# Context keys, probabilities and values as fp16 pairs in a two-loop decoder layer

## The diff under test

Weights `wk` are split into fp16 halves in the preparation. In the first loop every batch's context is loaded, its largest magnitude is found (a reduction on VectorE, a spreading transpose on TensorE, a second reduction), it is scaled by a power of two and split into two fp16 halves (high part on ScalarE, low part on VectorE), and is stored with its two scales to DRAM. The second loop loads these halves, makes the key projection from three fp16 products and the context transposes from two fp16 products each. The transposed probabilities and the values of self-attention are also split: ScalarE writes the high part, VectorE the low part, and the value product is three fp16 products. In the second loop the final products (`tail`) move from the transposes' banks to the key projection's bank, the feed-forward moves one iteration later, and the order of work is rewritten on every engine in both loops.

```diff
--- before.py
+++ after.py
...
+PROB_UP = 2.0 ** 14
+C_UP = 2.0 ** 14
+K_UP = 14.0 * float(np.log(2.0))
+CXW = 2 * E + 4
...
-        probt = sb("probt", [P, 8, NG * P])
+        probt = sb("probt", [P, 2, 8, NG * P], FP16)
...
+            def load_ctx(b):
+                if counts(b):
+                    sp.wait_ge(s_clo, b)
+                sp.sem_inc(s_passed_sp, 1)
+                sp.dma_start(cx[:, :], d["ctx"][bass.ds(b, 1), :, :].rearrange("o p e -> (o p) e")).then_inc(s_cx, 16)
+
+            def store_ctx(b):
+                sp.wait_ge(s_cdown, 2 * b + 2)
+                sp.sem_inc(s_passed_sp, 1)
+                sp.wait_ge(s_clo, b + 1)
+                sp.sem_inc(s_passed_sp, 1)
+                sp.dma_start(cx_dram[bass.ds(b, 1), :, :].rearrange("o p e -> (o p) e"), cx_all[:, :]).then_inc(s_cst, 16)
...
-                nc.scalar.copy(probt[:, k, :], scores[:, 2 + k % 2, :]).then_inc(s_pte, 1)
+                nc.scalar.activation(probt[:, 0, k, :], scores[:, 2 + k % 2, :], ACT.Copy, scale=PROB_UP).then_inc(s_phi, 1)
...
+                nc.scalar.activation(v_next[:, 0, :], scores[:, 0, 256:512], ACT.Copy, scale=V_DOWN).then_inc(s_vhi, 1)
 
             def v_move(c):
                 if counts(2 * c):
                     act.wait_ge(s_av, 2 * c)
-                act.wait_ge(s_vnext, c + 1)
-                nc.scalar.copy(v[:, :], v_next[:, :]).then_inc(s_v, 1)
+                act.wait_ge(s_vlo, c + 1)
+                nc.scalar.copy(v[:, :, :], v_next[:, :, :]).then_inc(s_v, 1)
...
+            def ctx_high(b):
+                if counts(16 * b):
+                    act.wait_ge(s_cst, 16 * b)
+                act.wait_ge(s_cup, b + 1)
+                nc.scalar.activation(cx_all[:, 0:E], cx[:, :], ACT.Identity, scale=cup[:, 0:1]).then_inc(s_chi, 1)
...
+            def prob_low(c, k):
+                dve.wait_ge(s_phi, 8 * c + k + 1)
+                nc.vector.scalar_tensor_tensor(probt[:, 1, k, :], scores[:, 2 + k % 2, :], PROB_UP, probt[:, 0, k, :], ALU.mult,
+                                               ALU.subtract).then_inc(s_plo, 1)
+
+            def v_low(i):
+                if counts(i + 1):
+                    dve.wait_ge(s_vhi, i + 1)
+                nc.vector.scalar_tensor_tensor(v_next[:, 1, :], scores[:, 0, 256:512], V_DOWN, v_next[:, 0, :], ALU.mult,
+                                               ALU.subtract).then_inc(s_vlo, 1)
...
+            def ctx_max(b):
+                dve.wait_ge(s_cx, 16 * (b + 1))
+                nc.vector.tensor_reduce(cmax[:, :], cx[:, :], AX.X, ALU.max, apply_absolute_value=True).then_inc(s_cmax, 1)
+
+            def ctx_all(b):
+                dve.wait_ge(s_spread, b + 1)
+                nc.vector.tensor_reduce(call[:, :], acc[3][:, NN * P:NN * P + P], AX.X, ALU.max).then_inc(s_call, 1)
+
+            def ctx_power(b):
+                dve.wait_ge(s_call, b + 1)
+                nc.vector.tensor_scalar(cpow[:, :].bitcast(I32), call[:, :].bitcast(I32), 0x7F800000, None,
+                                        ALU.bitwise_and).then_inc(s_cpow, 1)
+
+            def ctx_down(b):
+                if counts(16 * b):
+                    dve.wait_ge(s_cst, 16 * b)
+                dve.wait_ge(s_cpow, b + 1)
+                nc.vector.tensor_scalar(cdown, cpow[:, :], P_LEAST, 1.0 / C_UP, ALU.max, ALU.mult).then_inc(s_cdown, 1)
+
+            def ctx_up(b):
+                dve.wait_ge(s_cdown, 2 * b + 1)
+                nc.vector.tensor_scalar(kscale, cdown, shared["scale_k"][:, 0:1], None, ALU.mult).then_inc(s_cdown, 1)
+                nc.vector.reciprocal(cup[:, :], cdown).then_inc(s_cup, 1)
+
+            def ctx_low(b):
+                dve.wait_ge(s_chi, b + 1)
+                nc.vector.scalar_tensor_tensor(cx_all[:, E:2 * E], cx[:, :], cup[:, 0:1], cx_all[:, 0:E], ALU.mult,
+                                               ALU.subtract).then_inc(s_clo, 1)
...
+            def spread_max(b):
+                if counts(2 * b):
+                    pe.wait_ge(s_qka, 2 * b)
+                pe.wait_ge(s_cmax, b + 1)
+                nc.tensor.transpose(acc[3][:, NN * P:NN * P + P], cmax[:, 0:1].to_broadcast([P, P]), id32[:, :]).then_inc(s_spread, 1)
...
-                    pe.wait_ge(s_pte, 8 * c + k - 1)
+                    pe.wait_ge(s_plo, 8 * c + k - 1)
...
-                pe.wait_ge(s_pte, 8 * e + 4 * n + 4)
-                for j in range(NJ):
-                    k = NJ * n + j
-                    last = nc.tensor.matmul(acc[2 + n][DH * j:DH * j + DH, :], v[:, k * DH:(k + 1) * DH], probt[:, k, :],
-                                            start=True, stop=True)
+                else:
+                    pe.wait_ge(s_call, batches if isinstance(e, int) and e + 3 > batches else e + 3)
+                pe.wait_ge(s_plo, 8 * e + 4 * n + 4)
+                for a, w in ((0, 0), (1, 0), (0, 1)):
+                    for j in range(NJ):
+                        k = NJ * n + j
+                        last = nc.tensor.matmul(acc[2 + n][DH * j:DH * j + DH, :], v[:, a, k * DH:(k + 1) * DH], probt[:, w, k, :],
+                                                start=(a == 0 and w == 0), stop=(w == 1))
...
-        tail = bt
+        tail = [bk[:, h, :] for h in range(2)]
...
-                if counts(4 * kb):
-                    sp.wait_ge(S["k_full"], 4 * kb)
+                if counts(kb):
+                    sp.wait_ge(S["kinv_ready"], kb)
+                    sp.sem_inc(S["passed_sp"], 1)
+                    sp.wait_ge(S["cxt_full"], 2 * kb)
                 sp.sem_inc(S["passed_sp"], 1)
-                sp.dma_start(cx[:, :], rows(d["ctx"], kb)).then_inc(S["cx_loaded"], 16)
+                sp.dma_start(cx_all[:, :], rows(cx_dram, kb)).then_inc(S["cx_loaded"], 16)
 
...
+            def key_bias(b, j):
+                dve.wait_ge(S["k_top"], 4 * b + j + 1)
+                nc.vector.tensor_scalar(kbias[:, j:j + 1], kneg[:, j:j + 1], kscale, K_UP, ALU.mult, ALU.add).then_inc(S["k_max"], 1)
...
+                    if counts(2 * b - 2):
+                        pe.wait_ge(S["xt_ready"], 2 * b - 2)
                 if counts(4 * b + j):
                     pe.wait_ge(S["k_exp"], 4 * b + j)
+                cols = slice(j * P, (j + 1) * P)
                 for h in range(2):
-                    last = nc.tensor.matmul(bk[:, h, :], wk[:, j * P:(j + 1) * P], cx[:, h * BANK:(h + 1) * BANK],
-                                            start=True, stop=True)
+                    half = slice(h * BANK, (h + 1) * BANK)
+                    nc.tensor.matmul(bk[:, h, :], wk_hi[:, cols], cx_hi[:, half], start=True, stop=False)
+                    nc.tensor.matmul(bk[:, h, :], wk_lo[:, cols], cx_hi[:, half], start=False, stop=False)
+                    last = nc.tensor.matmul(bk[:, h, :], wk_hi[:, cols], cx_lo[:, half], start=False, stop=True)
                 last.then_inc(S["k_full"], 1)
 
...
-            def context_transpose(b, g, x):
+            def context_transpose(b, g):
                 if g == 0:
                     pe.wait_ge(S["cx_loaded"], 16 * (b + 1))
                 if g:
                     pe.wait_ge(S["cxt_out"], 2 * b + 1)
-                elif x:
-                    if counts(8 * b):
-                        pe.wait_ge(S["kt_out"], 8 * b)
+                elif counts(8 * b):
+                    pe.wait_ge(S["kt_out"], 8 * b)
                 for s in range(4 * g, 4 * g + 4):
-                    last = nc.tensor.transpose(b_kt[:, (s % 4) * P:(s % 4 + 1) * P], cx[:, s * P:(s + 1) * P], id32[:, :])
+                    out_s, rows_s = b_kt[:, (s % 4) * P:(s % 4 + 1) * P], slice(s * P, (s + 1) * P)
+                    nc.tensor.matmul(out_s, cx_hi[:, rows_s], idh[:, :], start=True, stop=False)
+                    last = nc.tensor.matmul(out_s, cx_lo[:, rows_s], idh[:, :], start=False, stop=True)
                 last.then_inc(S["cxt_full"], 1)
 
...
-                    pe.wait_ge(S["kt_out"], 8 * b + 8)
-                    if k:
-                        pe.wait_ge(S["cxt_out"], 2 * b + 4)
+                    if not last_one(b):
+                        pe.wait_ge(S["k_exp"], 4 * b + 8)
...
             def squares(b):
                 pe.wait_ge(S["fin_out"], 2 * b + 2)
                 for s in range(NS):
-                    last = nc.tensor.matmul(b_kt[:, s:s + 1], sq[:, s * P:(s + 1) * P], ones[:, 0:1], start=True, stop=True)
+                    last = nc.tensor.matmul(tail[0][:, s:s + 1], sq[:, s * P:(s + 1) * P], ones[:, 0:1], start=True, stop=True)
                 last.then_inc(S["ss_full"], 1)
...
+            run(-1, True, True, False, False, False)
+            run(0, True, True, True, False, False)
+            run(1, True, True, True, True, False)
+            run(2, True, True, True, True, True)
+            run(3, True, True, True, True, True)
+            with eng.Fori(4, batches - 2) as i:
+                run(i, True, True, True, True, True)
```

(306 more changed lines are left out.)

415 lines of the change are left out of this document (160 added, 255 removed).

## The program it belongs to

```python
x = x + attn(layernorm(x))        # 32 heads of 32, 8 key/value heads
x = x + xattn(layernorm(x), ctx)  # 8 heads of 64:
#   qh = softmax(Wq @ q, over the head's 64) * 64**-0.5;  kh = softmax(Wk @ ctx, over the 1024)
#   context = kh @ vh.T;  out = context.T @ qh;  out = Wo @ out + bo;  out / norm(out) * g * sqrt(128)
x = x + ffn(layernorm(x))         # 1024 -> 512 -> 1024, codes quantised per row
```

## Where the time went without the edit

| | before |
|---|---|
| median of 3 runs | 2824.94 us (2821.28 to 2826.41) |
| profiled execution | 2830.53 us, span 2828.4 us |
| TensorE busy | 2611.0 us, 92% |
| VectorE busy | 2009.0 us, 71% |
| ScalarE busy | 1684.8 us, 60% |
| GpSimd busy | 1104.8 us, 39% |

### One profiled run, no edit

The page is one execution under the profiler, slowest core; times in us unless marked ns, Lnnn a source line. Parts: engine busy times, 40 slices in busy tenths (PEclk is TensorE's granted clock), DMA queues, the critical chain, the costliest instruction groups (busy, mean ns, idle before and its releaser), DMA issues.

```text
span 2828.4 us, 50158 instructions
## 1 busy us (share of the span) xinstructions
PE 2611.0 (92%) x15249; PEld 1457.6 (52%) x15312; DVE 2009.0 (71%) x3905; ACT 1684.8 (60%) x4214; POOL 1104.8 (39%) x907
## 2 busy tenths in 40 slices
PE   0999999999999999967999999999999999999994
PEld 0455555555555555533555555555555555555552
DVE  6766666666666666633878787878777777778784
ACT  1656555555556665534676666666666666675753
POOL 0334434444444444421434353434343434444442
PEclk9999999999999999988999999999999999999997
DMA  4011111111111111114011010101011111111110
GB/s 173 31 53 59 59 59 59 59 59 52 52 51 59 59 59 59 49 64 160 35 48 53 36 59 30 59 30 59 35 54 37 52 37 52 37 52 37 52 45 15
DMA packets 45028, 155.04 MB, mean 55 GB/s; under 512 B 5312, under 2 KB 6592, under 8 KB 44992
## 3 DMA queue, kind: packets, MB, share of 16 engines
q1 hardware_dynamic: 44992, 154.59, 14.8%
HBM read 104.24 MB, written 50.33 MB: 55 GB/s over the span
## 4 chain that ended last, share of the span: by engine, by line
PE 39%; DMA 4%; issue 4%; POOL 4%; DVE 2%; ACT 1%; SPq 0%; POOLq 0%; DVEq 0%; ACTq 0%
PE bt L1697 7%; PE bk L1610 7%; PE ba L1657 5%; DMA cx<-ctx 4%; PE bt L1647 4%; PE bt L1634 3%; PE bt L1704 2%; POOL rnorm L1122 2%; PE ba L1679 2%; PE bu L1679 2%; PE bq L1602 2%; PE bq L1600 2%; PE bq L1601 2%; PE bt L1728 1%; POOL xs L1116 1%
## 5 line engine op out<-in xcount | busy, mean ns | idle before, releaser
L409 POOL TENSOR_TENSOR prob<-prob,rsum 128x512 f32<-128x512 f32 x256 | 277.1, 1095 | 657.3 <-DVE rsum L580 657.3
L462 ACT ACTIVATE prob<-prob,negmax 128x128 f32<-128x128 f32 x1024 | 396.2, 390 | 34.3 <-DVE negmax L576 33.2
L1105 POOL TENSOR_TENSOR qe<-qe,qinv 128x512 f32<-128x512 f32 x256 | 266.6, 1044 | 257.3 <-DVE qinv L1363 256.8
L1369 DVE TENSOR_REDUCE kneg<-bk 128x1 f32<-128x1024 f32 x128 | 156.1, 1219 | 225.4 <-PE bk L1610 225.4
L1179 ACT COPY kext<-bt 128x512 f32<-128x512 f32 x256 | 147.8, 577 | 202.3 <-PE bt L1647 199.3
L1122 POOL TENSOR_TENSOR rnorm<-ssq,x_minus_half 128x8 f32<-128x8 f32 x32 | 52.8, 1649 | 537.6 <-DVE ssq L1470 537.6
L470 ACT COPY probt<-scores 128x512 f32<-128x512 f32 x256 | 144.5, 591 | 194.2 <-PE scores L830 194.2
L1657 PE MATMUL ba<-kext,cxt 128*128 128x512 f32 x512 | 257.5, 595 | 0.0
L1610 PE MATMUL bk<-cx,x_wk 128*128 128x512 f32 x512 | 248.5, 608 | 8.0 <-ACT kexp L1172 8.0
L1697 PE MATMUL bt<-qet,gm 128*128 128x512 f32 x512 | 233.7, 599 | 0.0
L1184 ACT ACTIVATE qe<-qe,x_scale_q 128x512 f32<-128x512 f32 x256 | 182.2, 724 | 68.4 <-DVE qe L1352 64.4
(11 more groups left out here) (187 smaller groups left out, 6060.8 us busy)
## 6 DMA issues: line engine op xcount, KB each, us to landing
xa<-x SPq DMA_DIRECT2D x32, 512.0 KB, 3.7
xres<-x SPq DMA_DIRECT2D x32, 512.0 KB, 4.7
x_dram<-x SPq DMA_DIRECT2D x32, 512.0 KB, 2.9
xn_dram<-xn_all SPq DMA_DIRECT2D x32, 512.0 KB, 2.6
x_xn<-xn_dram SPq DMA_DIRECT2D x32, 512.0 KB, 3.2
cx<-ctx SPq DMA_DIRECT2D x32, 512.0 KB, 5.0
x_res<-x_dram SPq DMA_DIRECT2D x32, 512.0 KB, 5.7
out<-y SPq DMA_DIRECT2D x32, 512.0 KB, 2.6
```

Of the source, the lines that this page charges most:

```text
L409: nc.gpsimd.tensor_tensor(prob[:, k], prob[:, k], rsum[:, k].unsqueeze(2).to_broadcast([P, NG, P]), ALU.mult).then_inc(s_norm, 1)
L462: last = nc.scalar.activation(prob[:, k, g, :], prob[:, k, g, :], ACT.Exp, bias=negmax[:, k, g:g + 1], accum_out=psums[:, k, g:g + 1])
L1105: nc.gpsimd.tensor_tensor(e, e, qinv[:, r, :].unsqueeze(2).to_broadcast([P, XH, XD]), ALU.mult).then_inc(S["q_norm"], 1)
```

## Expected

TensorE was taken to bound both loops, so terms are its time: -55 (keys) - 28 (load wait) - 13 (value products) + 3 (transpose spreading the context maximum) + 15 (start and end) = -78 us, from 2825 to about 2748 us, range 2700 to 2805.

## Measured

New time over old: 0.9739, so faster.

The changed kernel takes 2751.37 us (median of 4 runs, 2745.64 to 2754.42) against 2824.78 us before. The ratio is 0.9739, 95% interval 0.972 to 0.9759. The profiled execution spans 2747.5 us, 80.9 us less than before.

A forecast was written before the change was run, and what follows sets the result against it.

The forecast's parts named there:

- The key products: Second loop, key projection: three fp16 products (0.65 us) replace one fp32 product (0.86 us), saving 55 us.
- The context transposes: Second loop: now twice as many fp16 products, counted as even, with no gain or loss.
- The gain from the waits: Second loop: the transposes' wait for the context load, 40.7 us in all, mostly goes; about -28 us.
- that still fits: First loop: VectorE's added work, 33.8 us of 36.4 us a batch, still fits, with little slack.
- The fp16 value products: First loop, attention: three fp16 rounds take 0.8 us instead of 1.00; two groups a batch give -13 us.
- VectorE's load: First loop: VectorE's busy time rises from 24.7 to 33.8 us of a 36.4 us batch.
- its three parts: First loop, VectorE: 24.7 us already busy, eight low parts of probabilities at 0.74 us, about 3 us for context.
- The longer start and end: Both ends of the deeper pipeline: 15 us added.
- The strongest way to the other side: First loop: probability transposes wait for VectorE's low parts, 3 us a batch, 96 us; about 2845 us; chance of slower 0.10.

## Review

### Why the prediction was right in its total, and wrong in its parts

The forecast of about 78 us less, 2748 us, met the measured 2751.37 us, and the change is faster by 73 us. The main cause is the second loop: 46.39 us a batch fell to 42.79, 115 us over 32 batches, and the first loop gave back 32 us (36.22 to 37.21 us a batch). The forecast had the first loop gain a little and the second gain much less than it did; the two errors cancelled, so that the total came this close is luck.

**The key products were sized right.** They were to save 55 us, from 0.86 us for an fp32 product and 0.65 us for the three fp16 ones in its place. With the order of work as changed but the keys still fp32, the second loop takes 44.60 us a batch; with the pairs 42.79. That is 1.81 us a batch, 58 us in all. The context transposes were counted as even: four fp32 ones took 0.44 us, their eight fp16 products take 0.45 us (1610.50 to 1610.95 in the trace).

**The gain from the waits was mis-sized.** The forecast counted one wait, that for the context load, at 28 us. The new order alone, with no fp16 product added, cut the second loop from 46.39 to 44.60 us a batch, 57 us in all. In the trace before, between 1500 and 2600 us (1100 / 46.39 = 23.7 batches), TensorE waited 21.5 us for the load, 9.5 us for GpSimd's inverse norms, 4.9 us for ScalarE's copy of the key-value product and 1.5 us for the normalised queries: 37.4 us, 1.58 us of the 1.79 us a batch. All of these are gone in the changed kernel's second loop, where TensorE is busy 398 of 400 us. The forecast read the largest line of the list and left out the others, although the new order puts other work in each of those places. How much of the 57 us is the earlier load and how much the rest of the order, no run separates; the load's line is 0.91 of the 1.58 us, 29 us over 32 batches, which is what the forecast counted.

**The first loop is where a step failed: "that still fits".** The fp16 value products do save what was forecast, 0.23 us in each of two groups a batch (1.00 to 0.77 us). VectorE's load was also forecast well: 33.8 of 36.4 us a batch (its three parts, 24.7, 5.9 and 3 us, add up to 33.6), and 362.3 us in 400 make 33.7 us in a batch of 37.21. But a sum of busy time below the period was taken as proof that TensorE would not wait. The low parts stand between one probability transpose and the next, and ahead of the normalised rows of the next batch; what counts is when each is due. With the pairs of probabilities and values taken out and everything else kept, the first loop takes 35.88 us a batch and the whole kernel 2710.05 us. So these pairs cost 1.33 us a batch, about 41 us in all, where 13 us of gain were forecast. They cost nearly as much, 1.15 us a batch (36.92 against 35.77), with no context work in the loop at all. The context work and its transpose cost only 0.11 us a batch when added alone, and the new order without any fp16 product saved 0.45 us (36.22 to 35.77). So the first loop's +0.99 us is -0.45 + 0.11 + 1.33.

**Most of that cost is one VectorE instruction that comes late and takes twice its time.** The next batch's normalised rows had a median of 806 ns before and 1617 ns in the changed kernel, and TensorE's wait for them was 0.95 us a batch. In the changed kernel they start together with GpSimd's last normalisation of the probabilities. With that GpSimd instruction held until the rows are written, and nothing else changed, the rows take 0.81 us, the first loop takes 36.40 us a batch, and the kernel takes 2726.73 us: 0.81 of the 1.33 us. Such a stretch costs time only where the rows are already late: with the pairs of probabilities and values taken out, the rows still take 1.22 us (median) beside GpSimd, and TensorE does not wait for them. The other 0.5 us, and the 0.46 us that the products save, go to what is late even with GpSimd held. In that trace the transposes of the rows still start 0.37 us late (0.80 instead of 0.43 us after the step before), since VectorE comes to the rows after a low part; one group of probability transposes starts 0.33 us late for its own low part (0.76 instead of 0.43 us); and smaller delays at the steps right behind these two make up the rest. This split was read from the trace and not tested by a run.

**The longer start and end** were put at 15 us; the profiled executions leave about 2 us for them (115 less 32 is 83, and the span fell by 80.9). That is a remainder, not a measured part.

The strongest way to the other side, that the probability transposes wait for VectorE's low parts and lose 3 us a batch, was named rightly in part. They do wait, but the larger wait is that of the normalised rows behind a low part. Together they came to 1.33 us net of the products' saving, too little to turn the sign.

### What to carry to other kernels

Products that are cheaper on the busiest engine are worth their price only if the engine that prepares their operands can deliver on time: compare not busy sums but, for each consumer, when its operand is finished, and take each part of such a change out alone, since a total can hide a part that loses. When an order of work is rewritten, add up all lines of the wait list of the engine that bounds the loop, not only the largest. And before moving an instruction of VectorE, look at what GpSimd does at its new place, and how long the result may take before TensorE needs it.

### What the runs showed of the hardware

A VectorE instruction that reads and writes fp32 in SBUF (128x1024, one tensor and two scalars per row) took 1.62 us where a GpSimd instruction on SBUF started with it, and 0.81 us in every batch with that GpSimd instruction held back. It also goes the other way, as the timeline of the kernel before shows:

```profile
1156.10 0.81 DVE L635 TENSOR_SCALAR xn<-xa,moments,rstd 128x1024 f32<-128x1024 f32 x1
1156.31 1.49 POOL L409 TENSOR_TENSOR prob<-prob,rsum 128x512 f32<-128x512 f32 x1
```

Here VectorE's record starts 0.21 us earlier; VectorE kept its 0.81 us, and GpSimd's normalisation took 1.49 us instead of its usual 1.04. VectorE's low parts from PSUM, 0.68 us, kept their time beside GpSimd. The Trainium skill, page "SBUF — State Buffer", section "Who interferes with whom", has VectorE and GpSimd share a pair of SBUF ports as an exclusive lock that makes the later one wait, and names this kind of VectorE instruction among those that can take it. Both stretched times go the way of that, though neither grew by all the time that the other still had to run (GpSimd by 0.45 us of 0.60, VectorE by 0.81 us of 1.07). In the changed kernel, however, VectorE's record starts at 1163.70, before GpSimd's at 1163.73, and VectorE is the one that is stretched. So the starts in these records do not tell which of the two goes first when they are 0.03 us apart.

Splitting four fp32 products of 32 columns side by side into twelve fp16 ones shortened the group from 1.00 to 0.77 us, about the same ratio as for the full-width key products (1.72 to 1.31 us).
